# Three PSUM banks for the score products of a recommendation kernel, two small results sharing one bank, and 23 products per body

**Profiler page.** How to read it: one execution, slowest core, us unless ns; L and a number is a source line. 1 busy time by engine, 2 the same in 40 slices (tenths; PEclk the granted TensorE clock), 3 DMA queues, 4 the chain that set the end, 5 groups by cost and what they waited for, 6 DMA issues and landing times.

```text
span 2461.8 us, 48702 instructions
## 1 busy us (share of the span) xinstructions
PE 2269.5 (92%) x18533; PEld 1252.4 (51%) x18533; DVE 1415.6 (58%) x4105; ACT 1187.5 (48%) x2210; POOL 1529.4 (62%) x1609
## 2 busy tenths in 40 slices
PE   3565579999999999999999999999999999999999
PEld 2444455555555555555555555555555554333333
DVE  4667676666667676666666666767666675000000
ACT  1111124444554455555555555555555554666665
POOL 7777777777777777777777777777777760000000
PEclk9667689999999999999999999999999999999999
DMA  5111139999999999999999899988999999989998
GB/s 178 53 53 53 53 129 363 360 369 372 321 322 375 371 329 331 326 350 355 328 329 323 304 328 326 324 306 299 323 325 326 329 346 360 406 332 415 417 417 349
DMA packets 230424, 755.60 MB, mean 307 GB/s; under 512 B 45744, under 2 KB 46000, under 8 KB 230192
## 3 DMA queue, kind: packets, MB, share of 16 engines
q1 hardware_dynamic: 178992, 647.52, 69.6%
q0 software_dynamic: 51200, 104.96, 13.5%
HBM read 342.70 MB, written 409.60 MB: 306 GB/s over the span
## 4 chain that ended last, share of the span: by engine, by line
PE 66%; POOL 23%; issue 8%; DVE 2%; DMA 1%; ACT 0%; ACTq 0%; DVEq 0%
PE sc_ps L414 46%; POOL emb L398 23%; PE a_ps L440 5%; PE l_ps L456 5%; PE et_ps L430 4%; PE a_ps L510 2%; PE a_ps L498 1%; PE a_ps L444 1%; PE b_ps L514 1%; PE b_ps L504 1%; PE a_ps L495 1%; DMA emb<-table,idx 1%; PE l_ps L469 0%; DVE plain L653 0%; ACT stage L548 0%
## 5 line engine op out<-in xcount | busy, mean ns | idle before, releaser
L398 POOL DMA_INDIRECT emb<-table,idx x1600 | 1528.5, 955 | 488.6 <-issue 486.3
L414 PE MATMUL sc_ps<-tab,final_t 128*128 128x512 f32 x3044 | 1469.0, 605 | 2.4 <-ACT stage L548 2.3
L548 ACT ACTIVATE stage<-sc_ps 128x512 f32<-128x512 f32 x1568 | 933.1, 596 | 732.8 <-PE sc_ps L414 731.2
L414 PEld LDWEIGHTS sc_ps<-tab,final_t 128*128 128x128 f32 x3044 | 502.6, 189 | 585.5 <-ACT stage L548 335.5
L564 ACT ACTIVATE emb_t<-et_ps 128x512 f32<-128x512 f32 (+1 forms) x448 | 242.9, 548 | 401.9 <-PE et_ps L430 401.6
L430 PE MATMUL et_ps<-const,emb 128*128 128x128 f32 x1600 | 256.9, 281 | 84.8 <-DMA emb<-table,idx 74.7
L430 PEld LDWEIGHTS et_ps<-const,emb 128*128 128x128 f32 x1600 | 192.8, 143 | 257.9 <-issue 164.9
L653 DVE TENSOR_REDUCE plain<-emb_t 128x16 f32<-128x512 f32 x384 | 263.4, 686 | 58.4 <-ACT emb_t L564 45.5
L440 PE MATMUL a_ps<-emb,cpad 128*32 128x129 f32 x6144 | 210.3, 288 | 3.9 <-DVE cpad L613 3.5
L456 PE MATMUL l_ps<-emb_t,q_pads 128*8 128x192 f32 x4096 | 194.3, 346 | 0.0
L440 PEld LDWEIGHTS a_ps<-emb,cpad 128*32 128x32 f32 x6144 | 180.0, 116 | 17.8 <-issue 10.3
(11 more groups left out here) (80 smaller groups left out, 1464.0 us busy)
## 6 DMA issues: line engine op xcount, KB each, us to landing
scores<-stage SPq DMA_DIRECT2D x776, 512.0 KB
tab<-table_t SPq DMA_DIRECT2D x436, 512.0 KB
emb<-table,idx POOLq DMA_INDIRECT x1600, 3.8
emb<-table_t SPq DMA_DIRECT2D x12, 512.0 KB, 7.7
scores<-stage SPq DMA_DIRECT2D x8, 336.0 KB
tab<-table_t SPq DMA_DIRECT2D x4, 336.0 KB
idx<-index SPq DMA_DIRECT2D x1, 787.5 KB, 4.5
w_sb<-w SPq DMA_DIRECT2D x1, 256.0 KB, 4.8
```

The costliest lines, as they stand in the source:

```text
L398: pool.indirect_dma_start(emb[b][:, t, 0:HID], None, table, bass.IndirectOffsetOnAxis(ap=idx[:, f, t:t + 1], axis=0),).then_inc(gathered[b ...
L414: nc.tensor.matmul(sc_ps[n % 2][:, 0:cols(q, c)], final_t[:, m * P:(m + 1) * P], home(u)[:, c * COLS:c * COLS + cols(q, c)], start=True, s ...
L548: nc.scalar.activation(stage[store % STAGES][:, c * COLS:c * COLS + cols(q, c)], sc_ps[n % 2][:, 0:cols(q, c)], ACT.Copy).then_inc(copied, 1)
```

**Starting point.**

| what | value |
|---|---|
| time, median of 3 runs | 2464.78 us (2463.72 to 2466.28) |
| the profiled execution: its time, its span | 2463.58 us, 2461.8 us |
| PE busy, 1500 to 2100 us | 599.27 of 600 us |
| PE busy, 2100 us to the end | 356.64 of 362 us |
| DMA share, 500 to 1000 / 1000 to 1500 / 1500 to 2100 us | 0.94 / 0.92 / 0.91 |
| ScalarE's copy of a product, 128x512 | 596 ns |
| moved by DMA | 755.60 MB; loads and stores of the hardware queue 69.6% of the 16 engines' span, gathers 13.5% |
| chain of waits, the largest shares | score products 46%, GpSimd's gathers 23% |

**Reference program.**

```python
item_emb = lut[seq]                               # (1024, 200, 128)
u = (item_emb @ s_w + s_b).reshape(b, s, K, HIDDEN).transpose(0, 2, 1, 3)
for _ in range(3):
    capsule_b = jnp.where(m == 0, -10000.0, capsule_b)
    c = softmax(capsule_b, axis=1)
    v = squash(jnp.einsum('bks,bksd->bkd', c, u))
    capsule_b = capsule_b + jnp.einsum('bksd,bkd->bks', u, v)
w = softmax(jnp.einsum('bd,bkd->bk', last_item, v), axis=-1)
final = jnp.einsum('bk,bkd->bd', w, v)
score = final @ emb_table.T                       # (1024, 100000), 409.6 MB
```

**Change tried.** The bank of the sums (`a_ps`) and that of the norms (`b_ps`) become the two halves of one bank, and the bank that is free so becomes a third for the scores: product n now waits for the copy of product n - 3, not of n - 2. VectorE now reads the queries out of that shared bank only after the product `terms_out`, which is written to the other half, has ended. The fourth gap of the bodies from 26 on has 9 products, not 8, so that a body has 23. The list of passes over the table is new for these counts: 468 loads of a piece (up to 512 KB) instead of 452.

```diff
+SCORE_BANKS = 3
 FILLS = (
...
-    (26, (1, 3, 2, 8, 2, 6)),
+    (26, (1, 3, 2, 9, 2, 6), (1, 3, 2, 9, 2, 6)),
 )
 PASSES = (
...
-    ((2,), 0, 12),
-    ((2, 3), 12, 38),
-    ((2, 3), 76, 94),
-    ((2, 3, 4), 94, 98),
...
+    ((2,), 0, 16),
+    ((2, 3), 16, 38),
+    ((2, 3), 76, 98),
+    ((3,), 0, 4),
...
-        a_ps = ps("a_ps", [P, 512])
-        b_ps = ps("b_ps", [P, 512])
+        ab_ps = ps("ab_ps", [P, 512])
+        a_ps, b_ps = ab_ps[:, 0:K * XS], ab_ps[:, K * XS:2 * K * XS]
...
-        sc_ps = [ps(f"sc_ps{n}", [P, 512]) for n in range(2)]
+        sc_ps = [ps(f"sc_ps{n}", [P, 512]) for n in range(SCORE_BANKS)]
...
-                if n >= 2:
-                    pe.wait_ge(copied, n - 1)
-                nc.tensor.matmul(sc_ps[n % 2][:, 0:cols(q, c)], final_t[:, m * P:(m + 1) * P],
+                if n >= SCORE_BANKS:
+                    pe.wait_ge(copied, n - SCORE_BANKS + 1)
+                nc.tensor.matmul(sc_ps[n % SCORE_BANKS][:, 0:cols(q, c)], final_t[:, m * P:(m + 1) * P],
...
             def take_back(i):
+
+                dve.wait_ge(terms_done, i + 1)
                 if routed(i):
                     dve.wait_ge(q_done, i + 1)
                     nc.vector.tensor_copy(q_own, q_out.rearrange("p y k x -> p y x k")).then_inc(q_ready, 1)
-                dve.wait_ge(terms_done, i + 1)
```

More of the change, by code:

```diff
@@ L47 @@
 RING, STAGES = 12, 8
+SCORE_BANKS = 3
 GAPS = 6
 FILLS = (
-    (10, (1, 3, 2, 8, 1, 4)),
-    (18, (1, 3, 2, 8, 2, 6)),
-    (22, (1, 3, 2, 8, 1, 4)),
-    (26, (1, 3, 2, 8, 2, 6)),
[4 rows of a table added]
 )
@@ L63 @@
     ((1, 2), 38, 76),
-    ((2,), 0, 12),
-    ((2, 3), 12, 38),
-    ((2, 3), 76, 94),
-    ((2, 3, 4), 94, 98),
[L68 to L83, removed]
+    ((2,), 0, 16),
+    ((2, 3), 16, 38),
+    ((2, 3), 76, 98),
+    ((3,), 0, 4),
+    ((3, 4), 4, 16),
+    ((3, 4), 38, 72),
+    ((3, 4, 5), 72, 76),
+    ((4, 5), 0, 4),
+    ((4, 5), 16, 38),
+    ((4, 5), 76, 90),
+    ((4, 5, 6), 90, 98),
+    ((5, 6), 4, 16),
+    ((5, 6), 38, 60),
+    ((6, 7), 0, 1),
+    ((5, 6, 7), 60, 72),
+    ((6, 7), 1, 4),
+    ((6, 7), 16, 38),
+    ((6, 7), 72, 90),
+    ((7,), 4, 16),
+    ((7,), 38, 60),
+    ((7,), 90, 98),
 )
 def gaps_of(i):
-    return next((gaps for first, gaps in reversed(FILLS) if i >= first), (0,) * GAPS)
+    return next((gaps[i % 2] for first, *gaps in reversed(FILLS) if i >= first), (0,) * GAPS)
 START_OF_BODY = [0]
@@ L548, in copy_score @@
                 nc.scalar.activation(stage[store % STAGES][:, c * COLS:c * COLS + cols(q, c)],
-                                     sc_ps[n % 2][:, 0:cols(q, c)], ACT.Copy).then_inc(copied, 1)
+                                     sc_ps[n % SCORE_BANKS][:, 0:cols(q, c)], ACT.Copy).then_inc(copied, 1)
             def gap(i, n):
@@ L615, in _ @@
             for t in (mask[:, :, :], pooled[:, :, :, :], terms[:, :], cpad[:, :, :, :], q_pads[:, :], v_sb[0][:, :, :, :], v_sb[1][:, :, :, :],
-                      a_ps[:, :], b_ps[:, :], l_ps[:, :, :]):
+                      ab_ps[:, :], l_ps[:, :, :]):
                 step(nc.vector.memset(t, 0.0))
```

**Effect.** Change in run time: -1.3%.

The changed kernel took 2433.99 us (median of 4 runs, 2430.45 to 2434.42), beside 2464.25 us of the kernel before: a ratio of 0.9872, 95% interval 0.986 to 0.9884. It is faster by 30 us. The profiled execution has a span of 2428.7 us, against 2461.8. It is the fastest of the four, so the profiles differ by 33.1 us where the medians differ by 30.3.

A forecast was written before the change was run, and what follows sets the result against it. TensorE was taken to bound the kernel from about 500 us on. The sum was 2464.8 + 10 (bodies) - 47 (tail) + 2 (late pieces and gathers) = 2430 us, range 2408 to 2454.

The forecast's parts named there:

- The price of a product: Score products on TensorE: 0.86 us each unhindered, 0.935 to 0.945 with two banks; a third bank saves 0.075 to 0.08.
- The bodies: The 40 bodies with 23 products: each costs some 0.25 us more than before, +10 us in all.
- an allowance for late loads and gathers: In the bodies, 20 more stores and 16 more loads raise the DMA share: a few microseconds, +2 in the sum.
- The tail: After the bodies: 40 products fewer, about 131 MB at 417 GB/s, 314 us against 362, a gain of some 47 us.
- TensorE alone: In the tail, if only TensorE counted: other 332 products fall from 0.963 to about 0.87 us, 31 us more gain.
- The later read of the queries by VectorE: In the bodies: the read hides behind the two products after it, 1.88 us.
- The strongest way to end slower: Extra loads and stores saturate DMA: 40 bodies grow 1.3 us each, tail gives back only 38, 2475 us; slower: 0.07.

**Why the prediction was right, and where it was off.**

The measured outcome: 30 us less, from 2464.3 to 2434.0, and the main cause is that the third bank takes ScalarE's copy out of the way of TensorE's weight loads. In the bodies these loads waited 160.9 us for copies before and 7.6 after. That let 40 more products run in the bodies for 4.4 us, while the tail, the stretch from the last body on, fell from 369.7 to 332.3 us. With everything of the change kept but two banks for the scores, the kernel took 2474.8 us, 41 more: its tail was short too, 337.3 us, since the 40 products had left it, but its bodies took 1296.8 us instead of 1259.9.

**The price of a product: right, with the saving read a little too large.** The forecast read 0.86 us for a product that nothing holds and 0.935 to 0.945 with two banks. The nine products of the fourth gap, the longest run in a body, took 7.72 us, 0.858 each. The 0.945 came from the length of the profile's row, 7.56 us for eight, whose end overlaps the next work; up to the start of that work it was 7.40 us, 0.925 each, and 0.93 in the mean of the bodies. So the third bank saves about 0.07 us a product there, not 0.08. The Trainium skill, "TensorE: Matmul & The Clock Gate", section "Step-by-step: what each phase is for", says that TensorE pulls weight loads ahead of running matmuls when the row groups do not conflict or the load goes to the background weight buffer. The trace agrees as far as it shows: a load of 0.19 us starts every 0.43 us while matmuls run, once no copy is awaited.

**The bodies: right in kind, the size 10 us forecast (12 with an allowance for late loads and gathers) and 4.4 measured.** One body grew from 31.53 to 31.77 us, 0.24 where 0.25 was forecast; over pairs of bodies the usual growth is 0.20. The match is partly luck: the fourth gap alone grew by 0.30 us, and the products of the other gaps, for which the forecast had put nothing, gave 0.10 back. The rest of the difference is a few longer bodies of before that are gone and shorter last ones.

**The tail: a gain of 47 us forecast, 37.4 measured; this term was mis-sized.** The mechanism was right: the DMA engines take over and keep back the rest of what the bank gives. It was shown by halving the stores of the tail: with three banks the tail fell from 332.3 to 299.5 us, with two banks it stayed at 370.0 for 369.7. The size was off by the rate. The forecast took the 376 products that the kernel before copied from 2100 us on, in 362 us, and put 131 MB for what is left when 40 of them are gone. In the kernel after, the last 336 products are copied from 2105 us on, and 131.3 MB move from there to the end: the bytes were right. But the forecast took the best stretch's 417 GB/s for the whole, 314 us; the mean was 405, since two slices in the middle (down to 339 GB/s) and the end, where the last stores drain, run lower, so it took 324 us, a gain of 38 and not 47. What the forecast had for TensorE alone, 0.963 us a product falling to about 0.87, was close: with the stores of the tail halved it took 0.959 with two banks and 0.863 with three.

The errors of the two terms, 8 us too dear in the bodies and 10 too cheap in the tail, largely cancel. That is luck, and without it the forecast of 2430 us would not lie so near to 2434.

**What the forecast left out: GpSimd.** It named TensorE alone as the bound of the bodies. GpSimd issues a gather every 1.257 us, all but without a stop, 31.4 us for a body's 25, and its last gather starts at 2017.6 us before and 2013.1 after. With three banks and the old 22 products TensorE is done in about 30.9 us and waits for rows: that kernel took 2449.2 us, 16 less than before, its bodies from 26 on only 3.6 us less. Leaving out one gather in 25 there brought the bodies from 26 on to 30.8 to 31.1 us and the time to 2398.1, with 27 us of the gain in the bodies before, which GpSimd holds too. So the bank without the 23rd product is worth 16 us, the 23rd product without the bank costs 10 (2474.8), and together they gain 30 to 31: the extra product fills the time that the bank frees and that GpSimd would otherwise turn into a wait. The forecast had both parts in it and so was not hurt by the gap, but it could not have said that neither part stands for the whole.

**The later read of the queries by VectorE, forecast to hide behind two products: right where TensorE sets the pace.** VectorE waited longer for it, 62.4 us between 1000 and 2000 us instead of 41.3, yet in that stretch PE has no wait for the queries. Up to body 25 the read does show, as weight loads that wait 17.2 us for the queries instead of 4.4 and 3.8 us of waits of PE, but the time to body 25 stayed at 836.6 us. No run has the later read alone. The Trainium skill, "PSUM — Partial Sum Buffer", section "PSUM bank collisions raise a hardware error", says that TensorE and VectorE must not touch one bank on the same partitions at once; that is a reason for the new order, and no run here shows what happens without it.

**The strongest way to end slower, bodies that grow by 1.3 us because gathers and pieces arrive late, did not come about.** The DMA share in the bodies rose, from 0.92 to 0.94 between 836 and 2090 us, and PE's wait there for gathered rows only from 1.9 to 2.3 us.

**What to carry to other kernels.**

When two buffers alternate between a producer and a slightly faster consumer, look at where the wait stands, not only at whether the producer shows as busy: here PE read 599 of 600 us busy and still lost 0.07 us a product, since the weight load, which should run under the last matmul, was what waited. Before spending time that a change frees, list the pace of every engine per round of the loop, the one that never waits above all: it is the next bound, and putting more work into the round may be the only way to use what was freed. Where the DMA engines are going to hold a stretch, price it by bytes over a mean rate that includes its dips and its drain, not over the best stretch.

**What the runs showed of the hardware that I had not expected.**

With one core at work, loads and stores together ran at 402 to 405 GB/s over the whole tail of the three-bank kernels that store everything, and at 417 in full stretches of 60 us. The Trainium skill, "DMA: Bandwidth & Descriptors", section "Where 436 GB/s comes from", puts the ceiling of the SBUF ports at 435 GB/s and that of HBM at about 358 for a core, which is a stack's 716 over its two cores. The first agrees with these rows; the second is passed by them, and the measurement decides for this case. No run here has a second core at work.

GpSimd's gathers kept the same pace where nothing stopped them, a median of 944 or 945 ns and 0.30 us between two: in the kernel before, 40 start between 103 and 153 us with the DMA engines 0.19 busy, and 41 between 800 and 850 us with them 0.97 busy. What did stop them was a slower body: with two banks and 23 products, bodies of usually 32.3 to 32.8 us, GpSimd waited 11.1 us in nine stops for rows to be freed, and its last gather started at 2029.0 us.
